# One expert phase, skewed by one product: turns that begin with an up product, a tree of arms, one gelu of 768 columns per unit

## The edit

TensorE's order in a turn becomes up 0, the down product of the unit before (of the turn before, for unit 0), up 1, down 0; the last down product of an expert stands behind the loop, with the transposes of the next expert's five row tiles spread through it. Each unit has one and a half PSUM banks in one piece, and its two gelus and its subtraction take all 768 columns at once, but for the first unit of an expert, which still takes 512 and then 256. ScalarE does the gelus of one unit, a half of w1, a half of w2, unit by unit, where it did them for two units at a time. The number of row steps of the next expert is loaded into a register ahead of the last down product, and the arm is found by a tree of comparisons. At an expert's border VectorE splits all five row tiles and then adds the bias to the five output tiles. A gelu of one column is added at each expert's begin. In the diff, context that stays and renamed counts of semaphores are partly left out.

```diff
 LEAST = 256 // STEP
 ARMS = (4, 5, 6, 7, 8, 10)
 NARROW, WIDE = 512, 256
+ROW = NARROW + WIDE
 HALF = 3 * P
-ROW_BANKS = (5, 6, 7, 6, 7)
-EARLY = 3
-UNITS = 2 * FU
+ROW_BANKS = (5, 6, 7, 5, 6)
...
         tgx = ctx.enter_context(nc.sbuf_tensor("tanh_gx", [P, 1], F32))
         tgf = ctx.enter_context(nc.sbuf_tensor("tanh_gf", [P, 1], F32))
-        n_steps = ctx.enter_context(nc.sbuf_tensor("n_steps", [P, E], I32))
+        n_steps = ctx.enter_context(nc.sbuf_tensor("n_steps", [P, E + 1], I32))
         b1_sb = ctx.enter_context(nc.sbuf_tensor("b1_cols", [P, (E + 1) * FU], F32))
         with ExitStack() as one:
...
             if not isinstance(value, int) or value > 0:
                 eng.wait_ge(s, value)
-        def h_part(u, part):
-            if part == 0:
-                return psum[:, 5 + 2 * (u % 2), :]
-            return psum[:, 6, (u % 2) * WIDE:(u % 2 + 1) * WIDE]
-        H_COLS = (slice(0, NARROW), slice(NARROW, NARROW + WIDE))
-        def tiles_of(n):
+        h_banks = psum[:, 5:8, :].rearrange("p a n -> p (a n)")
+        def h_filling(u):
+            return h_banks[:, (u % 2) * ROW:(u % 2 + 1) * ROW]
+        def main_start(u):
+            return 0 if u % 2 == 0 else WIDE
+        def rest_start(u):
+            return NARROW if u % 2 == 0 else 0
+        def tiles_of(n, u):
             if n * STEP > NARROW:
-                starts = [i * P if i < HALF // P else NARROW + i * P - HALF for i in range(ST)]
+                starts = [main_start(u) + i * P if i < HALF // P else rest_start(u) + i * P - HALF for i in range(ST)]
                 return [(i, P, start, 1) for i, start in enumerate(starts)]
             tiles = -(-n * STEP // P)
-            return [(i, min(P, n * STEP - i * P), i * P, 1 if i < tiles - 1 else 1 + ST - tiles)
+            return [(i, min(P, n * STEP - i * P), main_start(u) + i * P, 1 if i < tiles - 1 else 1 + ST - tiles)
                     for i in range(tiles)]
         def kbd_blocks(kbd, n):
...
                                psum[:, ROW_BANKS[i], :].rearrange("p (c n) -> p c n", c=DC), ACT.Copy)\
                     .then_inc(xg_hi, 1)
+            def gelu_pair(u, cols):
+                bias = b1_cur[:, u:u + 1]
+                act.activation(h_f[:, u % 2, cols], h_filling(u)[:, cols], ACT.Gelu, bias=bias)
+                return act.activation(h_h[:, u % 2, cols], h_filling(u)[:, cols], ACT.Gelu, bias=bias)
             def gelus(e, u):
-                bias = b1_cur[:, u:u + 1]
-                for part in range(2):
-                    act.wait_ge(h_filled, e * UNITS + 2 * u + part + 1)
-                    if u == 0 and part == 1:
-                        act.wait_ge(xg_split, e * ST + ST)
-                    act.activation(h_f[:, u % 2, H_COLS[part]], h_part(u, part), ACT.Gelu, bias=bias)
-                    act.activation(h_h[:, u % 2, H_COLS[part]], h_part(u, part), ACT.Gelu, bias=bias)\
-                        .then_inc(h_gelu, 1)
+                act.wait_ge(h_filled, e * FU + u + 1)
+                if u == 0:
+                    gelu_pair(u, slice(0, NARROW)).then_inc(first_gelu, 1)
+                    act.wait_ge(xg_split, e * ST + ST)
+                    gelu_pair(u, slice(NARROW, ROW)).then_inc(h_gelu, 1)
+                else:
+                    gelu_pair(u, slice(0, ROW)).then_inc(h_gelu, 1)
+            act.sem_inc(h_gelu, UPL)
             for u in range(UPL):
                 w1_high(u, 0)
                 w2_high(u, 0)
...
             with act.Fori(0, E) as e:
                 act.wait_ge(b1_taken, e + 1)
-                for u in range(0, FU, UPL):
+                act.activation(spare[:], b1_cur[:, 0:1], ACT.Gelu)
+                for u in range(UPL):
                     gelus(e, u)
-                    gelus(e, u + 1)
-                    if u == FU - UPL:
-                        for i in range(EARLY):
-                            rows_hi(e + 1, i)
                     w1_high(u + UPL, e)
-                    w1_high(u + UPL + 1, e)
-                    w2_high(u + UPL, e)
-                    if u == FU - UPL:
-                        for i in range(EARLY, ST):
-                            rows_hi(e + 1, i)
-                    w2_high(u + UPL + 1, e)
+                for u in range(UPL, FU):
+                    w2_high(u, e)
+                    gelus(e, u)
+                    w1_high(u + UPL, e)
+                w2_high(FU, e)
+                for i in range(ST):
+                    rows_hi(e + 1, i)
+                w2_high(FU + 1, e)
         @block.tensor
...
                                        ident[:])
                 ins.then_inc(xg_turned, 1)
-            def turn_late_rows(e):
-                for i in range(EARLY, ST):
-                    pe.wait_ge(xg_split, e * ST + i - 1)
-                    turn_row(e, i)
             def up(e, at, k, n):
-                def columns(dst, cols):
-                    return product(dst[:, 0:cols.stop - cols.start],
+                def columns(start, cols):
+                    return product(h_filling(k)[:, start:start + cols.stop - cols.start],
                                    [(w1_h[:, k, c, :], w1_l[:, k, c, :], xT_h[:, c, cols], xT_l[:, c, cols])
                                     for c in range(DC)])
                 cols = n * STEP
-                pe.wait_ge(w1_split, at + (2 * k + 2))
-                pe.wait_ge(xg_split, e * ST + (ST if k else min(-(-cols // P), EARLY if cols > NARROW else ST)))
+                pe.wait_ge(w1_split, at + (UPL + k + 1))
+                if k == 0:
+                    pe.wait_ge(xg_split, e * ST + ST - 1)
                 if cols <= NARROW:
-                    columns(h_part(k, 0), slice(0, cols)).then_inc(h_filled, 2)
+                    columns(main_start(k), slice(0, cols)).then_inc(h_filled, 1)
                 else:
-                    columns(h_part(k, 0), slice(0, HALF)).then_inc(h_filled, 1)
+                    columns(main_start(k), slice(0, HALF))
                     if k == 0:
                         pe.wait_ge(xg_split, e * ST + ST)
-                    else:
-                        pe.wait_ge(h_gelu, at + 2)
-                    columns(h_part(k, 1), slice(HALF, CAP)).then_inc(h_filled, 1)
-            def down(at, k, first, n):
-                pe.wait_ge(w2_split, at + (2 * k + 2))
-                pe.wait_ge(h_split, at + (2 * k + 1))
-                tiles = tiles_of(n)
-                second = HALF // P if n * STEP > NARROW else len(tiles) - 1
+                    pe.wait_ge(h_gelu, at + (UPL + k))
+                    columns(rest_start(k), slice(HALF, CAP)).then_inc(h_filled, 1)
+            def down_tile(k, tile, first):
+                i, rows, start, counts_for = tile
+                hh, hl = h_h[:, k, start:start + rows], h_l[:, k, start:start + rows]
                 wh, wl = w2_h[:, k, :], w2_l[:, k, :]
-                for i, rows, start, counts_for in tiles:
-                    if i == second:
-                        pe.wait_ge(h_split, at + (2 * k + 2))
-                    hh, hl = h_h[:, k, start:start + rows], h_l[:, k, start:start + rows]
-                    y = psum[0:rows, i, :]
-                    pe.matmul(y, hh, wh, start=first, stop=False, skip_group_check=not first)
-                    pe.matmul(y, hh, wl, start=False, stop=False, skip_group_check=not first)
-                    ins = pe.matmul(y, hl, wh, start=False, stop=True, skip_group_check=not first)
-                    if k == 1:
-                        ins.then_inc(odd_rows, counts_for)
+                y = psum[0:rows, i, :]
+                pe.matmul(y, hh, wh, start=first, stop=False, skip_group_check=not first)
+                pe.matmul(y, hh, wl, start=False, stop=False, skip_group_check=not first)
+                ins = pe.matmul(y, hl, wh, start=False, stop=True, skip_group_check=not first)
+                if k == 1:
+                    ins.then_inc(odd_rows, counts_for)
+                return ins
+            def down_first(e, n):
+                pe.wait_ge(w2_split, e * FU + (UPL + 1))
+                pe.wait_ge(first_split, e + 1)
+                for tile in tiles_of(n, 0):
+                    if tile[0] * P == HALF and n * STEP > NARROW:
+                        pe.wait_ge(h_split, e * FU + (UPL + 1))
+                    ins = down_tile(0, tile, True)
+                ins.then_inc(even_down, 1)
+            def down(at, k, n):
+                pe.wait_ge(w2_split, at + (UPL + 1 - k))
+                pe.wait_ge(h_split, at + (UPL + 1 - k))
+                for tile in tiles_of(n, k):
+                    ins = down_tile(k, tile, False)
                 if k == 0:
                     ins.then_inc(even_down, 1)
-            for i in range(EARLY):
+            def last_downs(e, n):
+                pe.wait_ge(h_gelu, e * FU + (UPL + FU - 1))
+                turn_row(e + 1, 0)
+                pe.wait_ge(h_gelu, e * FU + (UPL + FU))
+                turn_row(e + 1, 1)
```

(125 more changed lines are left out.)

## The program it belongs to

```python
x = x + tanh(g_xattn[0]) * attention(layernorm(x), ctx_1024, ...)
# the expert layer, on layernorm(x):
logits = x2d @ router_w.T + router_b
vals, idx = top_k(logits, 2)                     # two of 16 experts
packed = buf[:E * capacity].reshape(E, capacity, d)   # 16 x 640 x 512
h = gelu(einsum('ecd,edf->ecf', packed, w1) + b1[:, None, :], approximate=False)   # f = 2048
expert_out = einsum('ecf,efd->ecd', h, w2) + b2[:, None, :]
out = (gathered * w).reshape(tokens, k, d).sum(axis=1)
x = x + tanh(g_ffn[0]) * out
```

## Where the time went without the edit

| | us |
|---|---|
| median of 3 runs | 2090.12 (2089.39 to 2093.03) |
| profiled execution, its own time | 2083.68 |
| its span | 2082.0 |
| TensorE matmul (PE) busy | 1906.5 (92%) |
| VectorE (DVE) busy | 1114.2 (54%) |
| ScalarE (ACT) busy | 1198.7 (58%) |
| GpSimd (POOL) busy | 603.1 (29%) |

### One profiled run, no edit

The page is one execution under the profiler, slowest core; times in us unless marked ns, Lnnn a source line. Parts: engine busy times, 40 slices in busy tenths (PEclk is TensorE's granted clock), DMA queues, the critical chain, the costliest instruction groups (busy, mean ns, idle before and its releaser), DMA issues.

```text
span 2082.0 us, 32664 instructions
## 1 busy us (share of the span) xinstructions
PE 1906.5 (92%) x9908; PEld 1601.6 (77%) x9909; DVE 1114.2 (54%) x2389; ACT 1198.7 (58%) x2878; POOL 603.1 (29%) x429
## 2 busy tenths in 40 slices
PE   6799999997559999999999999999999999998994
PEld 4577777775448889888988987788887878997894
DVE  5576777765526553454356346555545455337532
ACT  2776666674037554575466457665656565448642
POOL 0332444454230421134033203404213040304403
PEclk9899999998679999999999999999999999999997
DMA  6022112211332533254244316435344352426511
GB/s 217 21 82 72 37 69 76 71 61 61 122 112 107 156 103 114 85 172 131 86 126 145 122 61 196 127 110 156 108 132 123 125 137 86 131 86 176 142 54 25
DMA packets 83985, 224.97 MB, mean 108 GB/s; under 512 B 12577, under 2 KB 13217, under 8 KB 83954
## 3 DMA queue, kind: packets, MB, share of 16 engines
q1 hardware_dynamic: 63042, 181.18, 24.4%
q0 software_dynamic: 20912, 43.42, 11.0%
HBM read 184.04 MB, written 40.52 MB: 108 GB/s over the span
## 4 chain that ended last, share of the span: by engine, by line
PE 76%; DVE 9%; issue 6%; ACT 5%; POOL 2%; DMA 1%; DVEq 0%; ACTq 0%; POOLq 0%; SPq 0%
PE banks L807 13%; PE banks L809 13%; PE banks L808 13%; PE banks L1015 11%; PE banks L1016 10%; PE banks L1017 10%; ACT prob L662 2%; PE banks L905 2%; PE banks L869 2%; DVE nmax L1151 1%; ACT h_h L775 1%; DVE h_l L1414 1%; PE banks L974 1%; DVE xT_l L1404 1%; DVE oT_l L1145 1%
## 5 line engine op out<-in xcount | busy, mean ns | idle before, releaser
L1414 DVE TENSOR_TENSOR h_l<-h_f,h_h 128x512 fp32r<-128x512 f32 (+1 forms) x512 | 298.6, 586 | 450.1 <-ACT h_h L775 444.4
L774 ACT ACTIVATE h_f<-banks,b_cur 128x512 f32<-128x512 f32 (+1 forms) x512 | 299.8, 585 | 292.8 <-PE banks L809 292.0
L807 PE MATMUL banks<-xT_h,w_h 128*128 128x384 f32 (+4 forms) x1344 | 444.6, 331 | 23.6 <-issue 12.2
L809 PE MATMUL banks<-xT_h,w_l 128*128 128x384 f32 (+4 forms) x1344 | 442.5, 329 | 0.0
L808 PE MATMUL banks<-xT_l,w_h 128*128 128x384 f32 (+4 forms) x1344 | 442.3, 329 | 0.0
L623 POOL TENSOR_SCALAR y_w<-y_sb,tab_cur 128x512 f32<-128x512 f32 x80 | 174.4, 2180 | 889.9 <-DVE y_sb L1419 889.9
L1015 PE MATMUL banks<-w_h,h_h 128*128 128x512 f32 (+1 forms) x1008 | 401.5, 398 | 18.0 <-DVE h_l L1414 17.9
L1016 PE MATMUL banks<-w_l,h_h 128*128 128x512 f32 (+1 forms) x1008 | 393.8, 391 | 0.0
L1017 PE MATMUL banks<-w_h,h_l 128*128 128x512 f32 (+1 forms) x1008 | 393.2, 390 | 0.0
L760 ACT ACTIVATE w_h<-raw_w 128x512 fp32r<-128x512 f32 x258 | 165.0, 640 | 263.4 <-PE banks L1017 263.4
L1398 DVE TENSOR_TENSOR w_l<-raw_w,w_h 128x512 fp32r<-128x512 f32 x258 | 182.2, 707 | 234.1 <-ACT w_h L760 234.0
(11 more groups left out here) (146 smaller groups left out, 2370.1 us busy)
## 6 DMA issues: line engine op xcount, KB each, us to landing
raw_w<-in_w SPq DMA_DIRECT2D x258, 512.0 KB, 4.1
out_rows<-x SPq DMA_DIRECT2D x37, 256.0 KB, 2.2
x_sb<-in_x SPq DMA_DIRECT2D x8, 1024.0 KB, 6.1
xr<-in_x SPq DMA_DIRECT2D x8, 1024.0 KB, 8.1
xn_rows<-xn SPq DMA_DIRECT2D x32, 256.0 KB, 2.1
b_sb<-in_b SPq DMA_DIRECT2D x16, 256.0 KB, 4.4
xg<-xn_rows,tab_next POOLq DMA_INDIRECT x85, 4.0
xn_rows<-x SPq DMA_DIRECT2D x5, 256.0 KB
```

Source lines behind the costliest of these rows:

```text
L774: act.activation(h_f[:, u % 2, H_COLS[part]], h_part(u, part), ACT.Gelu, bias=bias)
L807: pe.matmul(dst, ah, bh, start=(i == 0), stop=False)
L809: ins = pe.matmul(dst, al, bh, start=False, stop=(i == n - 1))
L1414: dve.tensor_tensor(h_l[:, u % 2, H_COLS[part]], h_f[:, u % 2, H_COLS[part]], f32(h_h[:, u % 2, H_COLS[part]]), ALU.subtract).then_inc(h_s ...
```

## Expected

TensorE was taken to set the pace in the expert phase. Terms -20 (turns), -9 (borders), +6 (VectorE queue) and last output rows 1 to 2 us later were summed as about -24, giving 2066 us, range 2046 to 2084.

## Measured

Faster: a run takes 1.3% less time than it did.

| | us |
|---|---|
| median after | 2060.81 (2057.93 to 2068.22, 4 runs) |
| median before, on the same chip | 2091.57 (2089.39 to 2094.52, 4 runs) |
| ratio after to before | 0.9866, 95% interval 0.9845 to 0.9887 |
| span of the profiled execution | 2056.3 (2082.0 before) |
| ScalarE busy | 1128.2 (1198.7 before) |

The ratio is a gain of 1.34%, 28 us of 2091.57; the two medians differ by 30.8 us. The first phase is as long as it was: the first up product starts at 600.8 us (600.2 before). The tail behind the last down product is 27.9 us (27.2). The gain lies in the expert phase, from the start of the first up matmul to that of the last down matmul: 1454.1 us before, 1427.1 after.

The account below looks back on a forecast made before the run.

Parts of the forecast that it names:

- -20: Turns of the expert phase: skewed product order removes nearly all 17.9 us of waiting for hidden rows, -20 us over the phase.
- The merged gelu: ScalarE, all 768 columns at once: about 900 ns per gelu; ScalarE needs less than before, which is off the path.
- The term of the borders: Experts' borders: spread transposes and a register loaded ahead return about half of 16.5 us, -9 us over the phase.
- The term against it: VectorE at borders: rows and biases queue ahead of the first hidden rows, about 0.4 us at 15 borders, +6 us.
- The tail: End of the kernel: the last output rows start 1 to 2 us later.
- The other side: Borders: row waits delay the next first gelu over 2 us more, 30 us or more, time about 2098; slower 0.09.

## Looking back

### Why the prediction was right

The forecast was 2066 us, 24 less than 2090.12; measured were 28 less by the ratio, 30.8 by the medians. The direction and the largest term held. Two smaller terms were mis-sized and a cost without a term came in; they partly cancelled, so that the total came this near is in part luck. The forecast's own terms (-20, -9, +6 and +1 to 2) also add up to -21 to -22, not to its -24.

- **The main cause: the products of a turn in skewed order, with ScalarE's and VectorE's orders that go with it.** The forecast took 20 us out of the turns; TensorE's lost time there fell from 21.7 to 2.6 us, by 19.1. Nearly all of it lies in the experts with few rows: 11.1 us in the three of 320 rows, 6.4 in the one of 256. Before, the second unit's up product alone covered two gelus and a subtraction; now an up and a down product do, and the chain of an expert of 320 rows is matmuls alone, 7.66 us a turn instead of 8.25. With the whole turn put back and the rest of the change kept, the time was 2091.37 us, no faster than before the change, and TensorE again waited 18.9 us in 38 places for the low half of the hidden rows (17.9 in 37 before, 6.9 in 6 with the change). Of the 31.0 us lost in its turns, 9.5 lie in the experts of 640 rows, which lost nothing there before; the other 21.5 agree with the 21.7 of before.
- **That -20 met -19.1 so well is partly luck.** The forecast let nearly all of the 17.9 us of waiting go; it fell by 11.0. Of the 6.9 us left, 6.2 stand in the first turns of the experts of 320 and 256 rows, where no down product of a unit before stands between. On the other side a turn's loss was larger than the idle time that the view shows: a turn of 320 rows became 0.59 us shorter, where 0.32 to 0.33 us of waiting had been seen in nearly every turn.
- **The merged gelu is worth nothing here.** The forecast called it off the path. With every gelu in 512 and 256 columns again the time was 2060.27 us against 2060.81, though ScalarE spent 603 us on gelus instead of 469. Its price was estimated at 900 ns, and the timeline shows 0.89 to 0.90 us for 768 columns; the subtraction, put at 0.93, took 0.98.
- **The term of the borders, half of 16.5 us, was sized too small.** Without the first two borders the loss there fell from 20.6 to 5.0 us, by 15.6 (12.9 over all borders), where 9 were forecast. Two parts of the change share it, and either of them undone brings most of it back: with the register loaded at the top and six comparisons the time was 2076.12 us and about 13 us of the 15.6 came back; with the last two row tiles transposed behind the last down product it was 2069.46 us and about 11 came back. So the two prices overlap and can't be added.
- **The term against it, 0.4 us at 15 borders for rows and biases queued on VectorE, did not come as a cost.** The queue is there: in an expert of 320 rows the first subtraction stands 0.83 us behind the gelu that it needs, where it stood 0.22 behind it before. But that gelu is done 0.5 us sooner, so the first down product starts 5.07 us after the first up product instead of 4.98 to 5.00, and the first turn loses 1.6 to 1.7 us as before.
- **A cost of 7.1 us came with the code of the arms, and the forecast had no term for it.** Ahead of the second and third experts TensorE stood for 2.9 and 3.0 us with packets of program code in or beside these stretches (that it waited for them is argued, not shown), and ran at half clock for 3.3 and 5.8 us behind them. The two borders and the first turns behind them lost 11.7 us instead of 4.6, 7.1 more. With six comparisons in a row no code packet fell near the third expert, and TensorE stood there for 1.2 us.
- **The tail** grew by 0.7 us (27.2 to 27.9), where 1 to 2 were forecast.

The sum, in lost time of TensorE: -19.1 in the turns, -15.6 at the later borders, +7.1 at the first two with what follows them, -0.4 in the other first turns: -28.0 us. The expert phase became 27.0 us shorter; after the change it also holds the transposes of two more row tiles (8 of 0.109 us, 0.9 in all), which stood behind the last down matmul before.

The other side, waits for rows that hold up the next expert's first gelu by 2 us more, did not come: after 800 us TensorE's up products waited 0.5 us in all for those rows. Counted from the first up product, the first gelu starts at 2.25 us instead of 2.76 in experts of 320 rows, and no later than before in the later ones of 448 and 512. In four of those of 640 it starts 1.3 to 1.4 us later, as it now waits for the whole up product; their first turns lose some 0.3 us by it.

### What to carry to other kernels

Where one engine fills and uses a buffer and others work on it between, look at what that engine does between the two: if it is shorter than the others' chain, moving the use one product later takes the wait out, and the others' orders have to move with it. Shorter work on an engine that waits for the path is worth nothing, even 134 us of it. When a loop's border is repaired, repair all that is waited for there, the data and the choice of the branch alike, and look in the trace for code packets where a branch is taken for the first time.

### What the runs showed of the hardware

Time was lost where program code came in. In the changed kernel code packets of 16 KB begin at 671.6, 674.7 and 675.7 us and at 760.9 and 764.2 us, in or beside the two stretches in which TensorE stands for 2.9 and 3.0 us. With six comparisons in a row, three begin at one border, TensorE stands there for 7.2 us, and none begin near 760; the kernel before, which also compares six times, has two at its first border and none at the second. That TensorE waited for these packets is argued from this, no semaphore shows it. Not every first use of an arm costs time: the arms of 320, 512 and 256 rows are first used at later borders, where no such packet is seen and TensorE loses 0.1 us at most. The Trainium skill (Runtime: NRT & Kernel Launch, section "Instruction fetch mechanics") says that code comes in blocks of 16 KiB and that a taken branch to a page outside the window waits for a DMA fetch. The trace agrees with the block (2 packets, 0.03 MB), and TensorE stood for about 3 us beside such packets; that a later branch between far arms waits again, as a window of two pages would have it, the trace does not bear out.

After those stops TensorE's granted clock was 0.50, 1.2 of 2.4 GHz, from 675.4 to 678.8 us and from 764.1 to 771.0 us, and full in the rest of the expert phase from 605 us on. The first turns there lost 1.7 and 2.9 us; those of later experts of the same sizes, at full clock, lost some 0.3, so the half clock cost about 1.4 and 2.6 us. The kernel before shows the same behind its stop of 2.5 us ahead of the ninth expert (half clock from 1316.6 to 1320.0 us, 1.7 us lost in the first turn). It does not follow every stop of this length: with the order of the products and the parts of the gelus put back, TensorE stood for 3.1 us ahead of the third expert, and the clock stayed full.
